# Mixing stage of a vision tower: decay buffers, the block operand and the order of the softplus steps

## The diff under test

The decay tile gets three buffers. ScalarE waits for `att` of three chunks earlier, and after the exponentials of chunks 3 and 4 and at the end it writes the block operand chunk by chunk, for head groups 0 and 1 together, in 15 activations (12 of 128 and 3 of 96 elements a row) in place of 6 of 304. The first two softplus steps of the next turn (`dtl_begin`) move behind the values of groups 0 and 1 on VectorE. On TensorE the projection of the next turn's `dt` and levels moves from after chunk 1 to the middle of chunk 2, between its decay and its level matmuls. Both of the first two groups of head matmuls wait for the whole block.

```diff
+        SLOTS_OF_DECAY = 3
...
-        decay = sb("decay", [R, 2, CHUNK * BOTH])
+        decay = sb("decay", [R, SLOTS_OF_DECAY, CHUNK * BOTH])
...
+            def block_part(i, n):
+                a, b = CHUNKS[n]
+                act.wait_ge(att_ready, DC * i + n + 3)
+                for c in range(SPT):
+                    ins = act.activation(att_block[:, 0:2, c, a:b, :], att[:, 0:2, a:b, :], ACT.Copy, scale=seq_of[:, c * SEQ:c * SEQ + 1])
+                ins.then_inc(block_by_act, 1)
...
-                    if n >= 2:
-
-                        act.wait_ge(att_ready, DC * i + n + 1)
-                    act.activation(decay[:, n % 2, 0:cols], ps_decays[n % 2][0:R, 0:cols], ACT.Exp).then_inc(decay_ready, 1)
-                act.wait_ge(att_ready, DC * (i + 1) + 2)
-                for g in range(2):
-                    for b in range(SPT):
-                        ins = act.activation(att_block[:, g, b], att[:, g], ACT.Copy, scale=seq_of[:, b * SEQ:b * SEQ + 1])
-                    ins.then_inc(block_by_act, 1)
+                    if n >= SLOTS_OF_DECAY:
+
+                        act.wait_ge(att_ready, DC * i + n - SLOTS_OF_DECAY + 3)
+                    act.activation(decay[:, n % SLOTS_OF_DECAY, 0:cols], ps_decays[n % 2][0:R, 0:cols], ACT.Exp).then_inc(decay_ready, 1)
+                    if n >= SLOTS_OF_DECAY:
+                        block_part(i, n - SLOTS_OF_DECAY)
+                for n in range(DC - SLOTS_OF_DECAY, DC):
+                    block_part(i, n)
...
-                if not last:
-                    dtl_begin(i + 1)
                 v.wait_ge(dt_copied, i + 1)
...
+                    if g == 1 and not last:
+                        dtl_begin(i + 1)
                     if g >= 1:
...
                 if g < 2:
-                    pe.wait_ge(block_by_act, 2 * i + g + 1)
+                    pe.wait_ge(block_by_act, DC * (i + 1))
...
                     ins.then_inc(decay_ps_ready, 1)
+                    if n == 2 and not last:
+                        project_dtl(i + 1)
                     pe.wait_ge(att_ready, DC * i + n + 1)
...
                     if n == 1:
                         query_keys(i)
-                        if not last:
-                            project_dtl(i + 1)
```

More of the change, by code:

```diff
@@ L1802, in weigh @@
                     a, b = CHUNKS[n]
-                    now = decay[:, n % 2, 0:(b - a) * BOTH].rearrange("p (t h) -> p t h", h=HEADS)
+                    now = decay[:, n % SLOTS_OF_DECAY, 0:(b - a) * BOTH].rearrange("p (t h) -> p t h", h=HEADS)
                     v.wait_ge(decay_ready, DC * i + n + 3)
@@ L1817, in turn @@
                     v.tensor_tensor(att[:, :, a:b, :].rearrange("p g t (c j) -> p (t c) g j", c=2),
-                                    decay[:, n % 2, 0:cols].rearrange("p (t g j) -> p t g j", g=GROUPS, j=GROUP),
+                                    decay[:, n % SLOTS_OF_DECAY, 0:cols].rearrange("p (t g j) -> p t g j", g=GROUPS, j=GROUP),
                                     ps_levels[n % 2][0:R, 0:cols].rearrange("p (t g j) -> p t g j", g=GROUPS, j=GROUP), ALU.mult).then_inc(att_ready, 1)
-                if not last:
-                    dtl_begin(i + 1)
                 v.wait_ge(dt_copied, i + 1)
```

## The computation

```python
zxbcdtdl = hidden_states @ in_proj_w.T + in_proj_b      # 256 -> z, xBC, dt, dl
xBC = silu(conv4(xBC)); x = xBC[..., :2048]; Bm, Cm = ...  # 32 heads of 64, state 128
dt = softplus(dt + dt_bias)
v = x * dt[..., None]
g = -exp(A_log) * dt
lam = softplus(L * dl)                                  # one factor per level and head
gc = cumsum(g, axis=1)
decay = exp(where(causal, gc[t] - gc[s], -inf))
lam_ts = lam[level(t, s)]
att = (Cm @ Bm.T) * decay * lam_ts                      # per head, t x s
y = att @ v + x * D
y = rms_norm(y * silu(z)) * norm_w
return y @ out_proj_w.T + out_proj_b
```

## Where the time went without the edit

| what | value |
|---|---|
| median of 3 runs | 1972.32 us (1967.32 to 1973.48) |
| the profiled execution | 1970.26 us |
| its span in the profile | 1968.5 us |
| mean granted TensorE clock | 0.886 |
| PE, DVE, ACT busy share of the span | 85%, 69%, 43% |
| first and last start of a head matmul (L1952) | 693.5 and 1483.0 us |
| head matmuls waiting for ScalarE's block operand | 14.7 us in 11 waits |

### Profiler output for the unedited kernel

How to read it: one execution, slowest core, us unless ns; L and a number is a source line. 1 busy time by engine, 2 the same in 40 slices (tenths; PEclk the granted TensorE clock), 3 DMA queues, 4 the chain that set the end, 5 groups by cost and what they waited for, 6 DMA issues and landing times. The chain is left out here.

```text
span 1968.5 us, 37765 instructions
## 1 busy us (share of the span) xinstructions
PE 1665.2 (85%) x11654; PEld 1444.0 (73%) x11654; DVE 1350.6 (69%) x3606; ACT 847.0 (43%) x2165; POOL 451.3 (23%) x611
## 2 busy tenths in 40 slices
PE   5888856999994799998998998989995369996998
PEld 3556646999993677867867867867774358886998
DVE  4774565666663778878878778788763557764787
ACT  2233325444441656647537547556551343331111
POOL 1221023343332211201202202202000335552343
PEclk8887856999997888998989989989986569998999
DMA  5540122332312110211211201201103223332222
GB/s 170 193 153 6 61 86 88 115 97 93 123 47 50 35 41 25 44 30 32 48 26 32 52 22 33 55 15 40 41 15 105 74 74 112 109 90 58 65 72 59
DMA packets 122925, 132.04 MB, mean 67 GB/s; under 512 B 56484, under 2 KB 103680, under 8 KB 121660
## 3 DMA queue, kind: packets, MB, share of 16 engines
q1 hardware_dynamic: 88516, 59.11, 10.9%
q0 software_dynamic: 23168, 51.22, 9.1%
q10 hardware_dynamic: 11170, 20.85, 3.1%
HBM read 81.75 MB, written 40.18 MB: 62 GB/s over the span
## 5 line engine op out<-in xcount | busy, mean ns | idle before, releaser
L1771 DVE SCALAR_TENSOR_TENSOR mx_xs<-mx_padded,mx_taps,mx_xs 128x228 f32<-128x228 f32 x594 | 233.6, 452 | 21.4 <-ACT mx_xs L1620 18.7
L1273 PE MATMUL x_ps_up<-x_rowsT_hi,x_up_hi 128*128 128x256 f32 (+1 forms) x668 | 195.4, 293 | 10.3 <-issue 5.4
L1273 PE MATMUL x_ps_up<-x_rowsT_lo,x_up_hi 128*128 128x256 f32 (+1 forms) x668 | 190.7, 286 | 0.0
L1273 PE MATMUL x_ps_up<-x_rowsT_hi,x_up_lo 128*128 128x256 f32 (+1 forms) x668 | 190.3, 285 | 0.0
L1961 PE MATMUL mx_ps_out<-w_out,mx_zs 128*114 128x256 f32 x704 | 175.9, 393 | 3.8 <-DVE mx_zs L1845 3.8
L1952 PE MATMUL mx_ps_fm<-mx_att_block,mx_vals 114*64 114x114 f32 x1408 | 166.1, 391 | 10.7 <-DVE mx_vals L1831 10.2
L1961 PEld LDWEIGHTS mx_ps_out<-w_out,mx_zs 128*114 128x114 f32 x704 | 119.5, 180 | 56.3 <-issue 27.9
L1284 PE MATMUL x_ps_down<-x_down_hi,x_inner_hi 128*128 128x256 f32 (+1 forms) x518 | 153.3, 296 | 4.5 <-DVE x_inner_lo L1227 2.8
L1557 POOL TENSOR_TENSOR mx_mark<-mx_mark 1x1 f32<-1x1 f32 x11 | 2.4, 214 | 658.2 <-DVE mx_index L1667 577.2
L1646 ACT ACTIVATE mx_y<-mx_zs 128x456 f32<-128x456 f32 x88 | 50.2, 581 | 233.0 <-DVE mx_zs L1845 233.0
L1186 ACT ACTIVATE x_act_out<-x_ps_up,x_up_bias 128x256 f32<-128x256 f32 x184 | 87.7, 477 | 144.4 <-PE x_ps_up L1273 144.4
(11 more groups left out here) (340 smaller groups left out, 4851.4 us busy)
## 6 DMA issues: line engine op xcount, KB each, us to landing
expert_rows<-x_result SPq DMA_DIRECT2D x48, 256.0 KB, 2.3
expert_rows<-tk_zeros ACTq DMA_DIRECT2D x9, 1024.0 KB
mx_att_block<-mx_att SPq DMA_DIRECT2D x198, 45.1 KB
tk_patches<-in_patches SPq DMA_DIRECT2D x22, 342.0 KB
x_up_raw<-in_w_in POOLq DMA_DIRECT2D x7, 1024.0 KB
x_down_raw<-in_w_out POOLq DMA_DIRECT2D x7, 1024.0 KB
normed_rows<-r_normed_half SPq DMA_DIRECT2D x22, 228.0 KB
lam_rows<-mx_level_parts SPq DMA_DIRECT2D x22, 228.0 KB
```

Of the source, the lines that this page charges most:

```text
L1273: ins = pe.matmul(out, wt[p][:, u, k, m * 128:m * 128 + w], xt[:, k, :], start=(k == 0 and c == 0), stop=(k == KE - 1 and c == 2))
L1771: v.scalar_tensor_tensor(dst, padded[:, n % RING, :, c:c + SEQ], taps[:, n, c:c + 1], dst, ALU.mult, ALU.add).then_inc(conv_step if c < TA ...
```

## Measured

New time over old: 0.9934, so faster.

| what | before | changed |
|---|---|---|
| median of 8 runs each | 1970.69 us (1964.53 to 1974.02) | 1955.30 us (1953.92 to 1962.88) |
| ratio | 1 | 0.9934, 95% interval 0.9914 to 0.9953 |
| span of the profiled execution | 1968.5 us | 1952.9 us |
| mean granted TensorE clock | 0.886 | 0.893 |
| ACT busy, instructions | 847.0 us, 2165 | 864.0 us, 2264 |

The ratio times 1970.69 us gives 13 us less; the two medians differ by 15.4 us. Of the 15.6 us between the two profiled spans, 12.4 lie between the first decay matmul (677.24 and 675.34 us) and the last head matmul (1483.00 and 1468.67 us); the other 3.2 lie in code that the change leaves alone. A turn before the change takes 76.2 us: its first decay matmuls start at 677.24 us in the first turn and at 1439.63 us in the eleventh (1449.1 us is that turn's last one of L2012).

What follows compares the result with a forecast made beforehand. The start of each turn's first head matmul was taken as the bound, its gain carried through eleven turns: 1.5 us a turn, 1972.3 - 16 = 1956 us, with 1947 to 1967 us in 8 of 10 cases.

Steps and rivals of the forecast that it cites:

- The exponentials wait for `att` two chunks back: Decay chunks: a third buffer recovers about half of VectorE's 2.1 us idle, so the last att ends some 1.0 us earlier.
- The heads wait for the block, and then for the values: Start of the head matmuls: at 922.68 with block, then values as releasers; they would start near 921.2.
- ScalarE's 15 block parts: ScalarE's block: 0.3 us apiece, 4.5 us in all, mostly hidden behind the chunks, ending 1.6 us after the last att.
- The two softplus passes: VectorE after the last att: the change takes these passes, about 1.3 us, from in front of the values.
- The sum: Whole mixing loop: heads start 1.5 us earlier a turn, 16 us over 11 turns, giving 1956 us.
- The losing case: Chunks and heads: 1.8 us extra ScalarE work and the low clock leave 1 us a turn, 1983 us; slower 0.05.
- The best case: ScalarE's block: parts of only 0.25 us each would bring the gain near 2.3 us a turn, 1947 us.

## Afterwards

### Why the forecast held in size, and where its steps were off

The change gained 13 us (ratio 0.9934, interval 0.9914 to 0.9953; medians 1970.69 and 1955.30 us); 16 us and 1956 us, in a range of 1947 to 1967, had been foretold. The main cause is the third decay buffer: with it alone added to the kernel before, the kernel took 0.9933 of the time (0.9910 to 0.9956), and with it alone taken out of the changed kernel 0.9978 (0.9965 to 0.9991). In what follows, times in a turn are counted from its first decay matmul, `att` is the product that VectorE finishes chunk by chunk, the heads are the first head matmuls, the block is their operand that ScalarE writes, and an ordinary turn is one in which TensorE's granted clock falls late (at 11.7 to 12.1 us in the changed kernel).

- **The exponentials wait for `att` two chunks back; a third buffer frees them, and the last `att` comes 1.0 us sooner.** Right, at 1.17 us (14.09 to 12.92 us). VectorE's waits for the exponentials in the turn fell from 2.1 to 1.0 us.
- **The heads wait for the block, and then for the values.** The first half was misread. Before the change group 0 needed only the first three of the six block activations, done at 15.55 us in the fourth turn, while its values were done at 16.14 and the heads started at 16.28: they waited for the values. It is the change itself, with all 15 parts required, that made the block the last to come.
- **ScalarE's 15 block parts cost 0.3 us each, are mostly hidden, and end 1.6 us after the last `att`.** The sizes were nearly right: 12 parts in 3.53 us, the end 1.77 us after `att`. What the forecast did not ask is whether that beats writing the block whole. It does not: with the block written whole after the last `att`, and all else changed, the heads started at 14.4 us of an ordinary turn in place of 14.84, because six large activations have served group 0 after three, while all 15 parts must end before either group starts. The Trainium skill, Perfetto Trace Analysis, Optimizing Scalar/DVE Operations, says that where ScalarE is not saturated but causes bubbles on other engines, "breaking up instructions may allow work to be completed sooner"; the runs here do not agree for the first group, which came 0.4 us later with the smaller instructions.
- **The two softplus passes, about 1.3 us, leave the front of the values.** They did, and with them back the first values end 1.3 to 1.4 us later, but the heads gained only 0.2 us, as the block parts then set their start: with the passes put back, heads at 15.03 us in place of 14.84. Only with the block written whole is the move worth more: heads at 15.07 us with the passes in front, at 14.4 with them behind.
- **The projection of the next turn's `dt` and levels, moved on TensorE between chunk 2's decay and level matmuls,** was given no price. It brought nothing in the chunks (the last `att` at 12.93 us with and without it). With it put back the kernel was the fastest, 0.9891 (0.9871 to 0.9911), by an interval that just misses the changed kernel's.
- **The sum: 1.5 us a turn, eleven times.** This step was too high. Seven turns gained 1.42 to 1.69 us, 1.44 the middle. Three gained 0.4, as the granted clock fell to 0.50 already at 9.0 us, while the last two of the five chunks were still due on TensorE; their last `att` came 1.03 us later than in the others. The eleventh turn lost 0.7 us (heads at 14.55 and 15.24): with no next turn to prepare it had no softplus passes to move, its last `att` ended 0.4 us later (12.94 and 13.34, the clock falling at 7.2 and 6.6 us), and its heads now waited for all 15 parts, 0.3 us more. Against this, the eight head groups took 0.16 us less in each of the first ten turns (29.21 to 29.05 us). In all, the loop took 12.4 us less.
- **The losing case: ScalarE's extra 1.8 us delays the chunks and the block, and the low clock reaches the heads.** In the chunks ScalarE's parts cost at most 0.06 us: the last `att` of an ordinary turn ends at 12.92 us with them and at 12.87 to 12.90 with the block written whole. The low clock reached no further into the heads, ending 18.5 to 19.3 us into the first ten turns where it had ended at 19.0 to 22.2; it cost time in the chunks of three turns instead, where the exponentials waited for TensorE and not for ScalarE's parts.
- **The best case: parts of 0.25 us each bring 2.3 us a turn, 1947 us.** This does not follow from its premise. The 1.77 us that the block takes behind the last `att` are six parts, so that 0.05 us less for each gives 0.3 us a turn, not 0.8; the other parts are hidden.

That the number held is in part luck. The third buffer alone brought the whole measured gain. The block in parts and the moved softplus steps, from which 0.5 us of the 1.5 us a turn was expected, brought 0.23 us together in an ordinary turn (heads at 14.84 us in place of 15.07) and nothing that the times tell apart. Nor do the times rank the variants with three buffers: four of them besides the changed kernel (third buffer alone, buffer and projection, block whole, softplus steps put back) lie at 0.9921 to 0.9933, with intervals that overlap. The code ahead of the loop, which all share, differed by up to 5.4 us between profiled executions.

That the low clock costs the 1.03 us is shown by the matmuls' durations in the same trace. Why it falls early in one turn and late in the next stays open: no run varied it alone. Shorter chunks alone need not bring it about: with the third buffer alone the last `att` ended at 12.9 us in all of the first ten turns, and the clock fell at 11.87 us or later in each of them. With the moved projection beside the buffer one turn of ten met the early fall, and with all changed but the block written whole seven, each in a single execution.

### What to carry to other kernels

When a chain passes through three engines in small pieces, one more buffer between two of them is worth at most what its reuse wait puts into the chain. Read that from the consumer's waits for the producer: VectorE waited 2.1 us for the exponentials, and 1.0 us of it stayed because TensorE then released them. The producer's own waits, 6.5 us here, say far too much. Splitting a last step to start it sooner only pays if the consumer of the first result does not have to wait for the last piece: count when the first group is served, not when the total ends. Where two things are ready close together, look at which ended last by its own rows before naming one as the wait. In a loop, look at every turn: an average of 1.2 us over ten turns was seven at 1.4 to 1.7 and three at 0.4, and the last turn was a loss. And before ranking variants that lie a few us apart, look at how much the code that they share differs between executions.

### What the hardware showed that was not expected

TensorE's clock fell to 1.2 GHz (granted clock 0.50) once in every turn of the mixing loop, in the thin stretch of the chunks. In the fourth turn TensorE had been busy for 7.58 of the 9.1 us and 1.95 of the 2.7 us ahead of the fall. The fall came at 9.0 us of the third turn and at 11.8 us of the fourth, after the same work in the first 9 us; the longest gap in TensorE's matmuls ahead of the early fall was 1.23 us. Level and decay matmuls took 1.03, 0.67 and 0.84 us at the low clock and 0.61, 0.43 and 0.52 at the high one, while 16 head matmuls took 1.94 to 1.97 us at the low clock and 1.87 us at the high one, close to the same.
